# First-layer score products over two adjacent token groups, and loops written out

## The diff under test

The moving operand of a first-layer score product is now a window of two adjacent groups, 256 columns, of which the reader uses the one wanted (`window`, `by_window`, `of_unit`). A bank holds two products of 256 columns, of groups `m` and `16 + m`, instead of four of 128. The readers, `exps_tok` on ScalarE and `group_max` on VectorE, take 2 x 128 values out of a bank with a step of two, and run 16 times a batch instead of 8. The hardware loops of all phases are replaced by the steps written out.

```diff
--- before.py
+++ after.py
@@ -88,11 +56,6 @@
     eng.wait_ge(sem, value)
 
 
-def held(eng, value):
-
-    return value if isinstance(value, int) else eng.to_reg(value)
-
-
 class Batch:
 
 
@@ -137,12 +100,7 @@
 
 def attention_steps(eng, step, first):
 
-    for i in range(first, 1):
-        step(0, i)
-    with eng.Fori(0, 2) as k:
-        for i in (1, 2):
-            step(k, i)
-    for i in (5, 6, 7):
+    for i in range(first, 8):
         step(0, i)
 
 
@@ -150,12 +108,8 @@
 
     step(0, -2)
     tail()
-    for i in (-1, 0, 1):
+    for i in range(-1, 7):
         step(0, i)
-    with eng.Fori(0, 2) as k:
-        for i in (2, 3):
-            step(k, i)
-    step(0, 6)
     ahead()
     step(0, 7)
 
@@ -179,10 +133,10 @@
         self.has_c, self.has_t = 0 <= i <= 7, i >= 1
 
 
-def token_group(u, half, c):
-
-
-    return 16 * half + GH * u + c
+def window(g):
+
+
+    return g - 1 if g % SLOTS == SLOTS - 1 else g
 
 
 def build(nc, A, out):
@@ -271,6 +225,9 @@
 
 
         by_group = lambda rows, par, side, g: big[0:rows, par, side, g::NGT]
+        by_window = lambda rows, par, side, g: big[0:rows, par, side, :].rearrange("p (c r) -> p c r", r=NGT)[
+            :, :, window(g):window(g) + 2]
+        of_unit = lambda bank, m: ps[:, bank, :].rearrange("p (a c r) -> p a c r", a=2, r=2)[:, :, :, m - window(m)]
         v_rows = sq[:, :].rearrange("p (t d) -> p t d", t=NT)
         v_group = v_sb[:, :, :, :, :].rearrange("p a t h e -> p a (t h) e")
         v_dram = nc.dram_tensor("v_scratch", (2, TOK, D), F32, kind="Internal").ap()
@@ -385,7 +342,7 @@
             def stack_rows(B, side, free):
 
 
-                made = held(sp, B.n * 3 + (side + 1))
+                made = B.n * 3 + (side + 1)
                 if side == 0:
                     wait(sp, st_ps, free)
                 sp.wait_ge(qkhi_done, made)
@@ -400,7 +357,7 @@
 
             def stack_tail(B, free):
 
-                made = held(sp, B.n * 3 + 3)
+                made = B.n * 3 + 3
                 wait(sp, st_ps, free)
                 sp.wait_ge(qkhi_done, made)
                 hi = qk_hi[TAIL:BLK, 2, :, :].bitcast(F32)
@@ -739,13 +696,12 @@
                     wait(act, maxrow_in[half], B.n * 16)
                 act.activation(negmax_tok[:, :], mx_tok[:, :], ACT.Copy, scale=-1.0).then_inc(negmax_done, 2)
 
-            def exps_tok(B, e):
-
-                act.wait_ge(st_ps, B.n * H + 2 * e + 2)
-                wait(act, av_ps, B.n * NG + (e // 2 - 1))
-                act.activation(prob[:, e % 4 * 2:e % 4 * 2 + 2, 0, :],
-                               ps[:, BANK_ST[e % 2], :].rearrange("p (a t) -> p a t", a=2), ACT.Exp
-                               ).then_inc(exp_done, 2)
+            def exps_tok(B, m):
+
+                act.wait_ge(st_ps, B.n * H + (m + 1))
+                wait(act, av_ps, B.n * NG + (m // GH - 1))
+                act.activation(prob[:, m % (2 * GH), 0, :].rearrange("p (a c) -> p a c", a=2),
+                               of_unit(BANK_ST[m % 2], m), ACT.Exp).then_inc(exp_done, 1)
 
             def exps(B, h):
                 act.wait_ge(st_ps, B.n * H + (h + 1))
@@ -777,7 +733,8 @@
                         act.preload_act_table_set(LN_SET)
                     for s in range(SLOTS):
                         if st.has_c and layer == 0 and s < 8:
-                            exps_tok(st.c, s)
+                            exps_tok(st.c, 2 * s)
+                            exps_tok(st.c, 2 * s + 1)
                         if st.has_c and layer == 1:
                             exps(st.c, s)
                         for g in groups_at(layer, st, s, O_COPY):
@@ -1008,14 +965,12 @@
                 dve.tensor_reduce(mx[:, :, h], ps[:, BANK_MAX[h % 2], :].rearrange("p (a t) -> p a t", a=NT),
                                   AX.X, ALU.max).then_inc(max_done, 1)
 
-            def group_max(B, e):
-
-                dve.wait_ge(max_ps, B.n * H + 2 * e + 2)
-                if e == 0:
+            def group_max(B, m):
+
+                dve.wait_ge(max_ps, B.n * H + (m + 1))
+                if m == 0:
                     wait(dve, negmax_done, B.n * 2)
-                g = token_group(e // 2, e % 2, 0)
-                dve.tensor_reduce(mx_tok[:, g:g + GH], ps[:, BANK_MAX[e % 2], :].rearrange("p (a t) -> p a t", a=GH),
-                                  AX.X, ALU.max).then_inc(max_done, 2)
+                dve.tensor_reduce(mx_tok[:, m::SLOTS], of_unit(BANK_MAX[m % 2], m), AX.X, ALU.max).then_inc(max_done, 1)
 
             def divide(B, g):
                 G = B.n * NG
@@ -1066,7 +1021,8 @@
                         if st.has_a and HEADS_T[layer] + 2 <= s < HEADS_T[layer] + 5:
                             qk_high(st.a, s - HEADS_T[layer] - 2)
                         if st.has_b and layer == 0 and MAX_TOK <= s < MAX_TOK + 8:
-                            group_max(st.b, s - MAX_TOK)
+                            group_max(st.b, 2 * (s - MAX_TOK))
+                            group_max(st.b, 2 * (s - MAX_TOK) + 1)
                         if st.has_c and layer == 1:
                             for h in late_heads(s):
                                 head_max(st.c, h)
@@ -1257,29 +1213,29 @@
                                     start=True, stop=True)
                 ins.then_inc(max_ps, 1)
 
-            def max_scores_tok(B, e):
-
-                if e == 0:
+            def max_scores_tok(B, m):
+
+                if m == 0:
                     pe.wait_ge(stack_in[B.par], stack_count(B, 0))
                     if B.first:
                         pe.wait_ge(mod_set, 2)
-                wait(pe, max_done, B.n * H + 2 * e - 2)
-                for c in range(GH):
-                    g = token_group(e // 2, e % 2, c)
-                    ins = pe.matmul(ps[:, BANK_MAX[e % 2], c * P:(c + 1) * P], by_group(KSUM, B.par, 0, g),
-                                    by_group(KSUM, B.par, 1, g), start=True, stop=True)
-                ins.then_inc(max_ps, 2)
-
-            def scores_tok(B, e):
-                if e == 0:
+                wait(pe, max_done, B.n * H + (m - 1))
+                for half in range(2):
+                    g = SLOTS * half + m
+                    ins = pe.matmul(ps[:, BANK_MAX[m % 2], half * TOK:(half + 1) * TOK].rearrange("p (c r) -> p c r", r=2),
+                                    by_group(KSUM, B.par, 0, g), by_window(KSUM, B.par, 1, g), start=True, stop=True)
+                ins.then_inc(max_ps, 1)
+
+            def scores_tok(B, m):
+                if m == 0:
                     for half in range(2):
                         pe.wait_ge(maxrow_in[half], B.n * 16 + 16)
-                wait(pe, exp_done, B.n * H + 2 * e - 2)
-                for c in range(GH):
-                    g = token_group(e // 2, e % 2, c)
-                    ins = pe.matmul(ps[:, BANK_ST[e % 2], c * P:(c + 1) * P], by_group(KSUM + 1, B.par, 1, g),
-                                    by_group(KSUM + 1, B.par, 0, g), start=True, stop=True)
-                ins.then_inc(st_ps, 2)
+                wait(pe, exp_done, B.n * H + (m - 1))
+                for half in range(2):
+                    g = SLOTS * half + m
+                    ins = pe.matmul(ps[:, BANK_ST[m % 2], half * TOK:(half + 1) * TOK].rearrange("p (c r) -> p c r", r=2),
+                                    by_group(KSUM + 1, B.par, 1, g), by_window(KSUM + 1, B.par, 0, g), start=True, stop=True)
+                ins.then_inc(st_ps, 1)
 
             def prob_v_tok(B, u):
 
@@ -1288,12 +1244,11 @@
                 if u == 0:
                     pe.wait_ge(v_in[B.par], 16 * B.pair + 16)
                 for half in range(2):
-                    e = 2 * u + half
-                    p4 = prob[:, e % 4 * 2:e % 4 * 2 + 2, 0, :]
                     for c in range(GH):
+                        m = GH * u + c
                         ins = pe.matmul(ps[32 * c:32 * c + 32, BANK_AV, half:TOK:2],
-                                        v_group[:, B.par, token_group(u, half, c), :],
-                                        p4[:, c // 2, c % 2 * P:(c % 2 + 1) * P], start=True, stop=True)
+                                        v_group[:, B.par, SLOTS * half + m, :],
+                                        prob[:, m % (2 * GH), 0, half * P:(half + 1) * P], start=True, stop=True)
                 ins.then_inc(av_ps, 1)
 
             def transpose_max(B, half):
@@ -1396,9 +1351,11 @@
                         if st.has_c and layer == 1:
                             scores(c, s)
                         if st.has_c and layer == 0 and s < 8:
-                            scores_tok(c, s)
+                            scores_tok(c, 2 * s)
+                            scores_tok(c, 2 * s + 1)
                         if st.has_b and layer == 0 and MAX_TOK <= s < MAX_TOK + 8:
-                            max_scores_tok(b, s - MAX_TOK)
+                            max_scores_tok(b, 2 * (s - MAX_TOK))
```

(1 more changed line is left out.)

## The computation

```python
qkv = (x @ qkv_w + qkv_b).reshape(n, t, 3, H, DH)
q, k, v = (qkv[:, :, 0], qkv[:, :, 1], qkv[:, :, 2])
attn = jnp.einsum('nthd,ntkd->nthk', q * scale, k)   # 16 x 16 for each token
attn = jax.nn.softmax(attn, axis=-1)
out = jnp.einsum('nthk,ntkd->nthd', attn, v)
```

## Baseline

| what | value |
| --- | --- |
| device time, median of 3 runs | 1082.83 us (1081.84 to 1086.28) |
| span of the profiled execution | 1078.9 us |
| PE busy in the span | 864.2 us (80%) |
| DVE, ACT, POOL busy | 508.0, 379.2, 397.3 us |
| instructions | 16775 |

### Its profile

The page is one execution under the profiler, slowest core; times in us unless marked ns, Lnnn a source line. Parts: engine busy times, 40 slices in busy tenths (PEclk is TensorE's granted clock), DMA queues, the critical chain, the costliest instruction groups (busy, mean ns, idle before and its releaser), DMA issues. The chain is left out here.

```text
span 1078.9 us, 16775 instructions
## 1 busy us (share of the span) xinstructions
PE 864.2 (80%) x5592; PEld 758.6 (70%) x5592; DVE 508.0 (47%) x1103; ACT 379.2 (35%) x839; POOL 397.3 (37%) x479
## 2 busy tenths in 40 slices
PE   1687989988989894799993458778877786689997
PEld 0247988987989883799993456556666664589897
DVE  4443333334233124455566457666665553345552
ACT  2032323423233234232332236456445545322321
POOL 7122223213122112555555344335433411265653
PEclk9796686675666676899997678889888987599999
DMA  6534224133241331000200331232123203000002
GB/s 227 188 67 94 46 49 90 36 64 66 27 94 38 57 111 50 1 12 7 81 7 0 67 72 30 44 74 62 27 55 72 62 12 132 6 6 8 12 5 94
DMA packets 67725, 60.79 MB, mean 56 GB/s; under 512 B 37864, under 2 KB 52712, under 8 KB 67408
## 3 DMA queue, kind: packets, MB, share of 16 engines
q1 hardware_dynamic: 67664, 60.01, 22.9%
HBM read 26.14 MB, written 4.76 MB: 29 GB/s over the span
## 5 line engine op out<-in xcount | busy, mean ns | idle before, releaser
L1210 PE MATMUL ps<-wqkv,hs 128*128 128x288 f32 (+1 forms) x672 | 131.7, 362 | 10.2 <-ACT y L690 3.5
L1455 PE MATMUL ps<-hs,big 128*128 128x256 f32 (+1 forms) x1008 | 130.4, 288 | 7.8 <-POOL hs L550 6.4
L1455 PEld LDWEIGHTS ps<-hs,big 128*128 128x128 f32 (+1 forms) x1008 | 127.0, 197 | 9.1 <-issue 8.0
L1210 PEld LDWEIGHTS ps<-wqkv,hs 128*128 128x128 f32 (+1 forms) x672 | 122.2, 247 | 15.7 <-ACT y L690 6.1
L576 POOL TENSOR_TENSOR o_lo<-o_y,o_hi 128x256 fp32r<-128x256 f32 x64 | 48.1, 751 | 225.6 <-DVE o_hi L1029 225.6
L1008 DVE TENSOR_REDUCE mx<-ps 128x2 f32<-128x512 f32 x128 | 85.7, 686 | 88.2 <-PE ps L1256 88.2
L755 ACT ACTIVATE prob<-ps 128x512 f32<-128x512 f32 x128 | 76.2, 597 | 131.1 <-PE ps L1312 130.9
L1468 PE MATMUL ps<-big,g_hi 128*128 128x288 f32 x576 | 118.7, 301 | 1.8 <-issue 1.8
L823 ACT ACTIVATE g_y<-ps 128x256 f32<-128x256 f32 x144 | 54.8, 384 | 165.2 <-PE ps L1455 133.2
L1256 PE MATMUL ps<-big 96*128 96x256 f32 x256 | 61.8, 336 | 53.5 <-DMA big<-qk_lo 49.5
L612 POOL TENSOR_TENSOR g_lo<-g_y,g_hi 128x768 fp32r<-128x768 f32 x48 | 88.9, 1854 | 38.7 <-DVE g_hi L1088 38.7
(11 more groups left out here) (109 smaller groups left out, 1509.8 us busy)
## 6 DMA issues: line engine op xcount, KB each, us to landing
big<-qk_hi SPq DMA_DIRECT2D x64, 252.0 KB
big<-qk_lo SPq DMA_DIRECT2D x32, 252.0 KB
ada_w<-in_ada_w SPq DMA_DIRECT2D x2, 2976.0 KB, 10.1
gate<-gates_scratch SPq DMA_DIRECT2D x32, 144.0 KB, 3.2
stage<-in_w SPq DMA_DIRECT2D x6, 576.0 KB, 7.1
stage<-in_wqkv SPq DMA_DIRECT2D x6, 432.0 KB, 7.2
stage<-in_w SPq DMA_DIRECT2D x6, 432.0 KB, 4.4
x_sb<-in_x SPq DMA_DIRECT2D x4, 576.0 KB, 8.4
```

The source lines that it names most:

```text
L1210: ins = pe.matmul(ps[:, bank, 0:D], hs[0:rows, B.par, a, tok], w[0:rows, b, cols], start=(n == 0), stop=(n == len(passes) - 1))
L1455: ins = pe.matmul(ps[:, BANK_F1[m % 3], 0:TOK], w1[0:rows, b, cols], hs[0:rows, B.par, a, :], start=(n == 0), stop=(n == len(passes) - 1))
```

## Forecast, written ahead of the run

The prediction took TensorE as the bound in the first block's attention, busy 33.0 of 36 us. Its sum was about 1083 - 75 + 10 - 5 = 1013 us, range 975 to 1050 us.

## Timing with the edit

Faster: a run takes 2.6% less time than it did.

| kernel | device time, median | ratio to before, 95% interval |
| --- | --- | --- |
| before | 1082.34 us | |
| after | 1050.87 us | 0.9737 [0.9699, 0.9774] |

The change made the kernel 2.6% faster by the ratio, and 31 us by the medians. 1013 us was predicted, in a range from 975 to 1050 us. The profiled spans are 1078.9 us before and 1049.5 us after.

The account below looks back on a forecast made before the run.

Parts of the forecast that it names:

- A product of twice the columns is cheaper here, so the change moves 512 products from a slow kind to a quick one: First block's attention, score products: 256 columns cheaper than 128 at 305 ns; gain put at 75 us, between 33 and 90.
- Against it, the weights are read with the same step, and their load starts only 0.12 us ahead of the first product.: First-layer score products: argument against the moving operand's step setting the price, which would add 141 us.
- The rival: Score products: moving operand's 32-element step sets price; 256 columns add 141 us, near 1220 us; slower by over 0.5%: chance 0.09.
- A shorter slow stretch should also let the clock rise.: TensorE in the first block's attention, granted clock 0.66: should rise; counted within the 75 us gain.
- The wait for the negated maximum should grow by 1 or 2 us a stage: Head of each stage, 3.13 us before: grows as work beside it quickens, about 10 us back over eight stages.
- Writing out the loops, a few us.: Hardware loops replaced by written-out steps: a few us of gain, 5 us in the sum.

## Review

### Why the prediction was wrong

The direction was right and the size was not: 1013 us was predicted, 1050.9 us measured. The largest term, a cheaper score product, brought nothing; what made the kernel quicker is TensorE's clock, with 47.9 us less busy time for the same other instructions, and 17.3 us of that came back as idle time. The steps of the prediction, one by one:

**"A product of twice the columns is cheaper here, so the change moves 512 products from a slow kind to a quick one" (75 us).** This step failed. The 512 first-layer score products took 156.4 us before and 157.6 us after. Their price is not set by the column count but by reading both operands in steps of 32 elements. With both operands read side by side, 256 columns cost 94.9 us for the 512 and 128 columns 96.8 us. With only the weights side by side the products stayed at 151.0 us, with only the moving columns at 142.5 us, as if the slower of the two reads set the pace. The unchanged sum hides two smaller effects: with 128 columns and the new order of the groups the products took 149.7 us, and the second group in the window put 7.9 us back. The two prices that I compared with, of the MLP's and the second block's products, were of operands read side by side, so they differed from these products in two things, and I put all of it down to the one that the change altered.

The Trainium skill bears on this on its page "Advanced Engine Details and Errata", section "SBUF Cachelines": reads that go to another 16-byte line each time are penalized, and at least two hits on a line are needed to hide the latency. The trace agrees on the first half: the 512 products fall from 157.6 to 94.9 us with the steps gone. The second half is not enough here: the new window reads two neighbouring elements at each step, and with the weights side by side its products still took 151.0 us. Nor does crossing a line seem to cost anything: counted in fours of elements from the start of a row, the windows of groups 3, 7 and 11 cross from one four to the next, and in the first of the two products, the one for the maximum, their median is 398 ns, against 437 to 453 ns for groups 1, 5, 9 and 13 at the same place in their slots.

**"Against it, the weights are read with the same step, and their load starts only 0.12 us ahead of the first product."** With this I dismissed the rival that the step of 32 elements in the moving operand sets the price. The rival was right on the step, and named one operand where both count; the number against it was the wrong one. The lead of the first load says nothing on how long loads take, and the profile before had that: a score weight load took 351 ns, the MLP's 197 ns. The rival's own price (141 us more) was also wrong: two elements side by side cost about what one did, 157.6 against 149.7 us.

**"A shorter slow stretch should also let the clock rise."** It was counted inside the 75 us, with no price of its own, and the clock is the main cause of the measured gain, though the slow products took no less time. Before, TensorE fell to half clock in the score slots although it was busy all the time (0.50 from 288 to 300 us in one stage); after, it held full clock there (1.00). Its work outside the score products, the same instructions, fell from 707.8 to 659.9 us, 47.9 us; fourteen qkv products in a row, for one, take 3.55 us at a granted clock of 0.50 and 2.04 us at 1.00, and of the 576 qkv products with 128 contraction rows 223 ran at half clock before and 111 after. Two parts of the change did this. The wide window is one: narrowing it to 128 columns put the granted clock of the first block's attention from 0.89 back to 0.74 and the time from 1050.9 to 1061.4 us. The order of the groups is the other: a bank now holds groups m and 16 + m, and with neighbouring groups one after the other in the narrow form, the clock fell on to 0.67, a weight load rose from 329 to 349 ns, and the time to 1080.3 us. So the order brought about 18.9 us and the width about 10.5 us; of the 29.2 us of busy time that the order saved, 9.1 us are the score products themselves and the rest is the other work, at the higher clock, and 10.4 us came back as idle time. With the 5.6 us of the loops the parts add to 35 us where the change brought 31 us; they were measured on different chips, so each is good to a few us only. The diff shows the order only as a change of index, and the prediction did not speak of it. Why groups that are neighbours in memory load more slowly in a row, and why the clock follows the width and the order, these runs do not show.

**"The wait for the negated maximum should grow by 1 or 2 us a stage" (10 us back).** The mechanism was right and the size too small: it grew from 26.0 to 50.1 us over eight stages, 3 us each. TensorE came to the wait sooner, while the transfer of 8 KB still landed behind the operand transfers issued ahead of it. With the transfer issued ahead of three of the six 252 KB transfers, the wait fell to 9.5 us and the kernel took 1028.3 us; issued from another engine's queue in its old place, it was still 52.7 us. The Trainium skill's page "DMA: Bandwidth & Descriptors", section "Issuing engines are not separate DMA queues", says that transfers run on the same 16 engines and interleave there, whoever issues them; the run with the other queue agrees that the issuer does not matter, and shows no gain from interleaving.

**"Writing out the loops, a few us."** Right: 5.6 us alone.

With both operands side by side, so at about the price that I had forecast, the kernel took 1004.3 us. That this is near 1013 us is partly luck: TensorE's busy time fell there by 103.3 us (864.2 to 760.9 us), 61.5 us of it in the score products, where I had put 75 us in all, and its idle time grew by 30.2 us, where I had put 10 us.

### What to carry to other kernels

Before a price is moved from one group of instructions to another, list all in which the two groups differ (here columns and the step of both reads), and look at the duration of the weight loads, not only at the matmuls. A TensorE that is busy all the time can still run at half clock, so read the granted clock of the stretch and price a change of clock over all the work in it. And when TensorE gets quicker, look at the transfer it will wait for next: putting a small urgent transfer ahead of large ones won about 23 us here, beside 31 us for the whole change.

### What the runs showed that I had not expected

- A product seems to go at the pace of the slower of its two reads: 157.6 us for 512 with both in steps of 32 elements, 151.0 and 142.5 us with one of them side by side, 94.9 us with both.
- The order of the groups matters: with groups that are neighbours in memory one after the other a weight load took 349 ns, with groups 16 elements apart 329 ns; the time was 1080.3 against 1061.4 us.
- A load in steps of 32 elements did not follow the clock (median 351 to 353 ns at a granted clock of 1.00 and of 0.50 with neighbours in a row, 332 to 333 ns at both with the groups apart, all with 128 columns); a load side by side did (192 and 333 ns, in the kernel with both operands side by side and 128 columns). So the step costs much at full clock and little at half.
- The granted clock fell to 0.50 in a stretch in which TensorE was busy 4.00 of every 4.00 us, and stayed at 1.00 with the wide products in the same slots.
- A queue of its own did not shorten the wait for a small transfer (52.7 against 50.1 us); its place in the order of issue did (9.5 us).
